# A graph stage whose loop turns over eight steps in place of four

## The chip, the core and the metric

The kernel runs on one core of a Trainium2 chip. The metric is device time in microseconds (us) of one execution; the figure that counts is the median of several executions. A profiled execution is a further one, taken with the hardware profiler on, and has a time of its own.

The core has five engines with an instruction stream each: TensorE (PE; its weight loads are shown as PEld), VectorE (DVE), ScalarE (ACT), GpSimd (POOL) and SyncE (SP). They wait for one another by semaphores alone. Names that end in q (PEldq, ACTq) in a view are the sequencer of that engine, which reads the stream, computes register values, waits and branches.

## What is computed

Two layers over 64 graphs of 256 nodes with 256 features, all in float32. Cut to what matters:

```
# layer 0
x = x + graph_conv(layernorm(x), adj, W, b)          # normalised adjacency, relu
x = x + (shared MLP + 2 of 4 small experts)(layernorm(x))
# layer 1
x = x + graph_conv(layernorm(x), adj + eye, W, b) * nodemask
x = x + (2 of 8 experts, 256 x 256 gelu MLPs)(layernorm(x))
```

The first three lines work graph by graph. The last sends each token to two experts.

## The kernel before

Instruction streams are written by hand, one block per engine (`block.sync`, `block.scalar`, `block.vector`, `block.gpsimd`, `block.tensor`). There are two stages.

**Graph stage.** The 64 graphs go in 32 pairs (`PAIRS`), 512 tokens each. One step k of each engine works on several pairs at once, as a software pipeline: pair k takes its first graph convolution (jobs `Z0`, `M0`), pair k-1 the shared MLP and the four small experts (`xT1`, `GL`, `S1`, `E1`, `EP`, `O1`), pair k-2 its second graph convolution (`Z1`, `M1`), pair k-3 its last layer norm (`xT3`) and pair k-4 the router (`RL`, `POS`) that decides where its tokens are written; GpSimd writes the rows of pair k-5 to memory. So there are `STEPS` = 36 steps, 0 to 35. A float32 product is split in a high and a low part and made with three matmuls (`mm3`, L1385, L1386, L1387).

On TensorE a step begins with the router product `RL` (L1496) and the transposes `xT1` of pair k-1 (L1397, out of `xnB`), then `Z0` (L1385 to L1387, out of `ATh`, `xhA` and `xlA`), and ends with the output product `O1` (`gated_out`, L1582 and L1385 to L1387). Buffers that outlive a step (`x`, `pay`, `idx`, `dsc`, `ATh`, `ATl`) stand in rings of four (`RING`), so that the step number modulo four is the slot; the adjacency stands in a ring of two.

**The loop of the graph stage.** `over_steps` (L337) lays out the steps for each engine in the same way: steps 0 to 4 in line, then a hardware loop `Fori` (L341) whose body holds four steps, turned six times (steps 5 to 28), then steps 29 to 35 in line. A step is named by a triple n: the loop's register (or None), the steps in a turn, and its number in the first turn. The wait values follow from it: `val`, `adj_value`, `x_value` and `scatter_value` give register x (counts per turn) + constant. No barrier stands at the end of a turn: the engines meet by the same semaphores as within one. Of the six branches of an engine five are taken, at the seams in front of steps 9, 13, 17, 21 and 25, and the sixth falls through to step 29.

**Expert stage.** 272 tiles of 128 tokens go in units of two (`over_units`, L369), in two loops of their own (L371 and L379) of 16 units a turn. SP gathers the units into a ring of eight, TensorE transposes and multiplies, GpSimd sends the rows back.

Of the kernel before, what the change touches and what calls it, by code (L numbers as in the profile page):

```python
# [21 lines left out]
PAIRS = GRAPHS // 2  # L22
RING = 4
# [71 lines left out]
def build(nc, a, out):  # L95
# [5 lines left out]
    with ctx:  # L101
# [230 lines left out]

        STEPS = PAIRS + RING
        FIRST = RING + 1
        TURNS = (PAIRS - 1 - FIRST) // RING

        def over_steps(eng, step):  # L337

            for k in range(FIRST):
                step((None, 0, k))  # L340
            with eng.Fori(0, TURNS) as j:  # L341
                for u in range(RING):
                    step((j, RING, FIRST + u))
            for k in range(FIRST + TURNS * RING, STEPS):
                step((None, 0, k))

        def adj_value(n):
# [1 line left out]
            return 16 * (n[2] // 2) + 16 if n[1] == 0 else n[0] * (16 * n[1] // 2) + 16 * (n[2] // 2) + 16  # L349

        def x_value(n):
            return 16 * (n[2] // RING) + 16 if n[1] == 0 else n[0] * 16 + 16 * (n[2] // RING) + 16

        def scatter_value(n):

            each = 2 * T * 16
            return each * (n[2] // RING) + each if n[1] == 0 else n[0] * each + each * (n[2] // RING) + each

        def active(n):
            return n[1] != 0 or 0 <= n[2] < PAIRS  # L360
# [41 lines left out]
        def _(sp):  # L402
# [52 lines left out]
            def step(k):  # L455
# [17 lines left out]
                if k[1] == 0 and k[2] == 1:  # L473
                    spare_rows()

            over_steps(sp, step)

            sp.wait_ge(counts_ready, 1)
# [34 lines left out]
        def _(act):  # L513
# [79 lines left out]
            def step(k):  # L593
# [27 lines left out]
                if D_:  # L621
                    if d[1] != 0 or d[2] >= RING:
                        act.wait_ge(scattered[slot(d)], scatter_value(d))
                    norm(d, "3", x[slot(d)], pay[slot(d)])
# [75 lines left out]
            degrees((None, 0, 0))  # L700

            over_steps(act, step)

# [46 lines left out]
        def _(dve):  # L751
# [265 lines left out]
            def row_scales(n):  # L1017

                s = slot(n)
                dve.wait_ge(rstd_ready["3"], val(n, 1, 1))  # L1020
                if n[1] != 0 or n[2] >= RING:
                    dve.wait_ge(scattered[s], scatter_value(n))
                V.scalar_tensor_tensor(out=pay[s][:, :, D + 3:D + 4], in0=mv["3"][:, :, 1:2], scalar=LN_EPS, in1=rs["3"][:, 0:T].unsqueeze(2),
                                       op0=ALU.add, op1=ALU.mult).then_inc(row_scaled, 1)
                V.tensor_copy(pay[s][:, :, D + 4:D + 5], mv["3"][:, :, 0:1])
                dve.wait_ge(row_scaled, val(n, 2, 1))
                V.tensor_scalar(pay[s][:, :, D + 3:D + 4], pay[s][:, :, D + 3:D + 4], 1.0, None, ALU.add).then_inc(row_scaled, 1)

            def step(k):
# [67 lines left out]
                if starts(k):  # L1097
                    dve.wait_ge(x_loaded[slot(nxt)], x_value(nxt))
                    stats(nxt, "0", x[slot(nxt)])
                    degree_factors(nxt)  # L1100
# [65 lines left out]
            split_low(0)  # L1166

            over_steps(dve, step)

            dve.wait_ge(idx_ready, PAIRS)  # L1170
# [536 lines left out]
```

## Time and profile before

| what | us |
|---|---|
| time, median of 3 executions | 1912.15 |
| lowest and highest of them | 1910.86, 1916.37 |
| the profiled execution's own time | 1920.5 |
| its span, first to last instruction | 1918.7 |
| graph stage, step 5 to step 29 by the `xT1` transposes of TensorE | 208.01 to 1118.81 |

The page of the profile gives busy time per engine, the span in forty slices, DMA queues, the chain that ended last, and the costliest groups of instructions. The timeline lists instructions in order of time with the idle time ahead of each and what ended it; "issue" stands where the engine waited for nothing that the profile shows. The view of one line lists all instructions of a line of the kernel, those of the sequencers too, with the shortest, median and longest duration. [...]

### The profile page before, as it was taken

Reading aid. Unit: us, or ns where it says so; the run is one execution under the profiler, and the core shown is the slowest. Engines: PE = TensorE matmul, PEld = TensorE weight load, DVE = VectorE, ACT = ScalarE, POOL = GpSimd, SP = SyncE. Lnnn points to the kernel's source line nnn. Section 1 sums busy time; section 2 is a strip of 40 time slices with the busy share of each in tenths; the row PEclk is TensorE's granted clock in tenths of the full one; section 3 lists DMA queues with packets and bytes.
Section 4 is the critical chain, followed back from the end, with each engine's and each line's share of the span. In section 5 each row is a group of like instructions: output and inputs, shape, how many; then the busy total and the mean of one; then the engine's idle time right before and its main releaser. Section 6 shows DMA issues by size and latency. Waiting matters only on the chain.

```text
span 1918.7 us, 43985 instructions
## 1 busy us (share of the span) xinstructions
PE 1796.4 (94%) x12967; PEld 1663.4 (87%) x12968; DVE 1389.0 (72%) x4252; ACT 1219.4 (64%) x2553; POOL 1051.3 (55%) x1344
## 2 busy tenths in 40 slices
PE   4699999999999999999999999975999999999997
PEld 3589899889889889898898999863999999999997
DVE  4688889898898888889988888768555555333332
ACT  3566777677777677767766777542565656555564
POOL 2432556555556565656555555535344444777777
PEclk8899999999999999999999999985999999999999
DMA  4301111211121122112111211033344434677775
GB/s 109 90 1 45 46 46 54 82 46 46 55 81 46 47 60 75 46 46 84 51 47 48 86 46 35 32 125 116 120 126 125 127 122 147 120 130 126 124 129 68
DMA packets 125283, 151.21 MB, mean 79 GB/s; under 512 B 17904, under 2 KB 112667, under 8 KB 125085
## 3 DMA queue, kind: packets, MB, share of 16 engines
q1 hardware_dynamic: 84902, 79.92, 15.7%
q0 software_dynamic: 38784, 67.82, 14.4%
q8 instruction: 96, 1.57, 0.3%
q10 hardware_dynamic: 1402, 1.08, 0.2%
q14 instruction: 99, 0.81, 0.2%
HBM read 76.69 MB, written 74.15 MB: 79 GB/s over the span
## 4 chain that ended last, share of the span: by engine, by line
PE 63%; DVE 17%; ACT 10%; issue 6%; POOL 3%; DMA 0%; ACTq 0%; SPq 0%; DVEq 0%; POOLq 0%
PE bank L1385 17%; PE bank L1387 16%; PE bank L1386 16%; PE bank L1609 6%; DVE st L798 3%; ACT xnA L555 3%; ACT xnB L555 2%; PE bank L1628 2%; DVE xlA L774 2%; ACT xhA L533 2%; PE bank L1397 1%; DVE hl L761 1%; ACT ATh L523 1%; DVE x L781 1%; PE bank L1516 1%
## 5 line engine op out<-in xcount | busy, mean ns | idle before, releaser
L1324 POOL DMA_INDIRECT routed<-pay,idx x248 | 253.6, 1023 | 87.4 <-issue 87.4
L1275 POOL TENSOR_TENSOR vp<-mv,ln_eps 128x4 f32<-128x4 f32 x128 | 25.7, 201 | 485.2 <-DVE mv L803 485.2
L1357 POOL DMA_INDIRECT out<-ysb,isel x136 | 211.7, 1557 | 68.3 <-issue 50.2
L1229 DVE TENSOR_TENSOR hTl<-bank,hTh 128x512 fp32r<-128x512 f32 x136 | 94.1, 692 | 200.3 <-ACT hTh L718 200.3
L1354 POOL DMA_INDIRECT out<-ysb,isel x136 | 134.0, 985 | 170.5 <-DVE ysb L1239 145.6
L718 ACT ACTIVATE hTh<-bank 128x512 fp32r<-128x512 f32 x136 | 81.3, 598 | 219.6 <-PE bank L1609 219.6
L1279 POOL TENSOR_TENSOR rs<-vp,minus_half 128x4 f32<-128x4 f32 (+1 forms) x128 | 171.1, 1337 | 17.7 <-DVE vp L813 10.2
L798 DVE BATCH_NORM_STATS2 st<-x 128x6 f32<-128x256 f32 x512 | 178.1, 409 | 2.5 <-DMA x<-in_x 2.4
L1385 PE MATMUL bank<-w1h,gTh 128*128 x544 | 166.4, 306 | 0.4
L1223 DVE SCALAR_TENSOR_TENSOR gTl<-bank,gTh 128x512 fp32r<-128x512 f32 x136 | 94.0, 691 | 99.0 <-ACT gTh L708 97.7
L1385 PE MATMUL bank<-xThB,w0h 128*128 128x512 f32 x384 | 161.2, 420 | 1.5 <-DVE hl L761 1.1
L1387 PE MATMUL bank<-w1h,gTl 128*128 x544 | 154.9, 285 | 0.0
L1386 PE MATMUL bank<-w1l,gTh 128*128 x544 | 154.7, 284 | 0.0
L1385 PE MATMUL bank<-w1h,hTh 128*128 x544 | 153.7, 283 | 0.0
L1386 PE MATMUL bank<-w1l,hTh 128*128 x544 | 153.7, 282 | 0.0
L1387 PE MATMUL bank<-w1h,hTl 128*128 x544 | 153.5, 282 | 0.0
L1387 PE MATMUL bank<-xThB,w0l 128*128 128x512 f32 x384 | 152.0, 396 | 0.0
L1386 PE MATMUL bank<-xTlB,w0h 128*128 128x512 f32 x384 | 151.8, 395 | 0.0
L761 DVE SCALAR_TENSOR_TENSOR hl<-bank,hh 128x512 fp32r<-128x512 f32 x192 | 128.8, 679 | 11.2 <-ACT hh L523 11.1
L523 ACT ACTIVATE hh<-bank 128x512 fp32r<-128x512 f32 x192 | 112.0, 597 | 36.8 <-PE bank L1387 36.7
L547 ACT ACTIVATE bank<-bank,dsc 128x256 f32<-128x256 f32 x256 | 100.4, 441 | 34.3 <-PE bank L1387 34.3
L1385 PE MATMUL bank<-ATh,xhA 128*128 128x256 f32 x256 | 87.1, 340 | 24.5 <-DVE xlA L774 17.0
(264 smaller groups left out, 6681.0 us busy)
## 6 DMA issues: line engine op xcount, KB each, us to landing
g<-routed SPq DMA_DIRECT2D x272, 130.5 KB, 2.4
adj<-in_adj SPq DMA_DIRECT2D x31, 512.0 KB, 5.6
x<-in_x SPq DMA_DIRECT2D x31, 512.0 KB
out<-ysb,isel POOLq DMA_INDIRECT x272, 3.6
routed<-cst SPq DMA_DIRECT2D x32, 130.5 KB, 5.1
routed<-pay,idx POOLq DMA_INDIRECT x256, 4.5
w1l<-in_w SPq DMA_DIRECT2D x16, 256.0 KB, 5.9
adj<-in_adj ACTq DMA_DIRECT2D x1, 512.0 KB, 5.1
```

The source lines that it names most:

```text
L523: nc.scalar.activation(dst, ps[BANK[job]][:, :], func).then_inc(hi_done[BANK[job]], 1)
L547: ins = nc.scalar.activation(half, half, ACT.Relu, scale=d[:, t:t + 1])
L761: ins = V.scalar_tensor_tensor(out=dst, in0=bank[:, :], scalar=0.0, in1=hi, op0=op, op1=ALU.subtract)
L798: ins = V.bn_stats(st[q][:, t, :], src[:, t, :])
L1279: G.tensor_tensor(rs[q][:, 0:cols], vp[q][:, 0:cols], minus_half[:, 0:cols], ALU.pow).then_inc(pow_ready[q], 1)
L1324: G.indirect_dma_start(out=routed[i], out_offset=bass.IndirectOffsetOnAxis(ap=idx[s][:, i, t:t + 1], axis=0), in_=pay[s][:, t, :], in_offs ...
L1354: G.indirect_dma_start(out=out, out_offset=at, in_=ysb[q][:, i, :], in_offset=None, bounds_check=TOK - 1, oob_is_err=False).then_inc(retur ...
L1357: G.indirect_dma_start(out=out, out_offset=at, in_=ysb[q][:, i, :], in_offset=None, bounds_check=TOK - 1, oob_is_err=False, compute_op=ALU ...
L1385: mm(o, left[0], right[0], start=start, stop=False)
L1386: mm(o, left[0], right[1], start=False, stop=False)
L1387: return mm(o, left[1], right[0], start=False, stop=stop)
L1609: ins = turn(ps[bank][:, c0:c0 + P], src(i, k), ident)
```

## The change

The loop's body holds eight steps (`LAP`, twice `RING`), and the loop turns three times in place of six. Steps 5 to 28 are still those in the loop, steps 0 to 4 and 29 to 35 still stand in line, and every step is what it was. The rings of buffers keep their four slots; `x_value` and `scatter_value` count two uses of a slot per turn in place of one, by the steps in a turn that stand in the triple.

```diff
         STEPS = PAIRS + RING
         FIRST = RING + 1
-        TURNS = (PAIRS - 1 - FIRST) // RING
+        LAP = 2 * RING
+        TURNS = (PAIRS - 1 - FIRST) // LAP
...
             with eng.Fori(0, TURNS) as j:
-                for u in range(RING):
-                    step((j, RING, FIRST + u))
-            for k in range(FIRST + TURNS * RING, STEPS):
+                for u in range(LAP):
+                    step((j, LAP, FIRST + u))
+            for k in range(FIRST + TURNS * LAP, STEPS):
                 step((None, 0, k))
...
         def x_value(n):
-            return 16 * (n[2] // RING) + 16 if n[1] == 0 else n[0] * 16 + 16 * (n[2] // RING) + 16
+            return 16 * (n[2] // RING) + 16 if n[1] == 0 else n[0] * (16 * n[1] // RING) + 16 * (n[2] // RING) + 16
...
-            return each * (n[2] // RING) + each if n[1] == 0 else n[0] * each + each * (n[2] // RING) + each
+            return each * (n[2] // RING) + each if n[1] == 0 else n[0] * (each * n[1] // RING) + each * (n[2] // RING) + each
```

All lines of the changed kernel behind L334 are one higher. The loop's branches are taken twice per engine, in front of steps 13 and 21; the seams in front of steps 9, 17 and 25 lie inside a turn.

TensorE, the end of the fourth step of a turn and the beginning of the next, before:

```order
L1386 MATMUL bank<-w0l,hh 128x256
L1387 MATMUL bank<-w0h,hl 128x256
L341 REGISTER_ALU
L341 COMPARE_AND_BRANCH
L1496 MATMUL bank<-rW,xT 128x8 x8
L1397 MATMUL bank<-cst,xnB 128x128 x8
L1385 MATMUL bank<-ATh,xhA 128x256
```

The same place now (the last `O1` product, then `RL` and the transposes):

```order
L1387 MATMUL bank<-w0l,hh 128x256
L1388 MATMUL bank<-w0h,hl 128x256
L1379 REGISTER_ALU
L1497 MATMUL bank<-rW,xT 128x8 x8
L1375 REGISTER_ALU
L1398 MATMUL bank<-cst,xnB 128x128 x8
L1404 REGISTER_ALU
```

The branch is gone from here, and what remains between the last product of one step and the router product of the next is one register addition, which gives a wait its value. (What stands behind the branch before is the code in line of step 29; the taken branch goes to the loop's top, which also begins with `RL`.)

GpSimd at the same place, before: the four passes that add the identity to the adjacency (L1304 to L1309), the branch, and then the code of step 29.

```order
L1307 TENSOR_TENSOR loop_tmp<-loop_tmp,ATh 128x512
L1309 TENSOR_TENSOR ATl<-loop_tmp,ATl 128x512
L341 REGISTER_ALU
L341 COMPARE_AND_BRANCH
L1275 TENSOR_TENSOR vp<-mv,ln_eps 128x4
L1279 TENSOR_TENSOR rs<-vp,minus_half 128x4
```

And now, inside a turn:

```order
L1308 TENSOR_TENSOR loop_tmp<-loop_tmp,ATh 128x512
L1310 TENSOR_TENSOR ATl<-loop_tmp,ATl 128x512
L1276 TENSOR_TENSOR vp<-mv,ln_eps 128x4
L1280 TENSOR_TENSOR rs<-vp,minus_half 128x4
```

Step follows step with no branch between them; no instruction of a step has changed its place.

## Rows read from the trace of the kernel before

**Rows 1.** The page's first part: busy time, share of the span, instructions.
```profile
PE 1796.4 (94%) x12967; PEld 1663.4 (87%) x12968; DVE 1389.0 (72%) x4252; ACT 1219.4 (64%) x2553; POOL 1051.3 (55%) x1344
```
**Rows 2.** TensorE's timeline (start, length, line, idle before) at steps 9, 13, 29.
```profile
358.87 3.37 PE L1496 MATMUL bank<-rW,xT 128*128 128x8 f32 x16 [2.02 <-issue]
...
509.10 0.28 PE L1387 MATMUL bank<-w0h,hl 128*128 128x256 f32 x1
511.10 2.13 PE L1496 MATMUL bank<-rW,xT 128*128 128x8 f32 x16 [1.73 <-issue]
...
1117.11 1.85 PE L1496 MATMUL bank<-rW,xT 128*128 128x8 f32 x16
```
**Rows 3.** Line L1496 on TensorE, 322 to 1117 us: what ended its idle time.
```profile
  issue: 8.5, 5
```
**Rows 4.** Line L341, 506 to 515 us: duration min/median/max, first and last start.
```profile
L341 ACTq COMPARE_BRANCH  x1: 45/45/45, 509.3 to 509.3; - x1
L341 POOLq COMPARE_BRANCH  x1: 53/53/53, 510.0 to 510.0; - x1
L341 POOLq FUSED_REGOPS  x1: 50/50/50, 510.3 to 510.3; - x1
...
L341 DVEq COMPARE_BRANCH  x1: 63/63/63, 511.3 to 511.3; - x1
L341 ACTq FUSED_REGOPS  x1: 50/50/50, 512.0 to 512.0; - x1
L341 DVEq FUSED_REGOPS  x1: 63/63/63, 514.4 to 514.4; - x1
```
**Rows 5.** TensorE's branches at L341 and L371, whole execution.
```profile
L341 PEldq COMPARE_BRANCH  x6: 83/3350/3772, 354.7 to 1115.1; - x6
...
L371 PEldq COMPARE_BRANCH  x4: 76/218/242, 1410.3 to 1610.4; - x4
```
**Rows 6.** TensorE's timeline: the `xT1` transposes of steps 4, 5, 8, 27, 28, 29.
```profile
169.85 1.07 PE L1397 MATMUL bank<-cst,xnB 128*128 128x128 f32 x8
...
208.01 1.07 PE L1397 MATMUL bank<-cst,xnB 128*128 128x128 f32 x8
...
320.11 1.07 PE L1397 MATMUL bank<-cst,xnB 128*128 128x128 f32 x8
...
1043.56 1.07 PE L1397 MATMUL bank<-cst,xnB 128*128 128x128 f32 x8
...
1081.97 1.07 PE L1397 MATMUL bank<-cst,xnB 128*128 128x128 f32 x8
...
1118.81 1.07 PE L1397 MATMUL bank<-cst,xnB 128*128 128x128 f32 x8
```
**Rows 7.** Stretches: length, PE busy (x), PEclk, DMA share, GB/s.
```profile
513.00:663.00 150.00, 147.22 (x1035) 0.99 0.19 58
663.00:817.00 154.00, 151.28 (x1041) 0.97 0.19 57
1043.00:1082.00 39.00, 38.54 (x267) 0.96 0.18 56
1082.00:1118.00 36.00, 35.70 (x254) 1.00 0.19 60
```
**Rows 8.** Stretches, one turn of L341 and of L371: PE, PEld, DVE, ACT, POOL.
```profile
507.20:657.80 150.60, 147.60 (x1038) 134.84 (x1037) 132.85 (x445) 108.03 (x234) 86.42 (x133) 0.99 0.19 58
1410.30:1476.80 66.50, 65.39 (x547) 63.99 (x546) 38.44 (x81) 40.50 (x80) 31.52 (x32) 1.00 0.41 125
```
**Rows 9.** Timelines of GpSimd and VectorE behind the seam at step 13.
```profile
518.31 0.20 POOL L1275 TENSOR_TENSOR vp<-mv,ln_eps 128x4 f32<-128x4 f32 x1 [7.06 <-DVE mv L803]
...
514.85 0.69 DVE L767 SCALAR_TENSOR_TENSOR xTlB<-bank,xThB 128x512 fp32r<-128x512 f32 x1 [1.91 <-ACT xThB L528]
```
**Rows 10.** TensorE's timeline: the first `Z0` matmul of step 8.
```profile
321.57 0.57 PE L1385 MATMUL bank<-ATh,xhA 128*128 128x256 f32 x1 [0.39 <-DVE xlA L774]
```
**Rows 11.** The page's third part, an instruction queue: packets, MB, share of 16 engines.
```profile
q8 instruction: 96, 1.57, 0.3%
```

## The prediction, made before the changed kernel ran

> **What bounds the kernel now.** I read the page first: TensorE is busy 94% of the span, VectorE 72% [rows 1], so a change pays where it closes a hole in TensorE or lets it run faster. Then TensorE's timeline at the seams of the graph loop. At a taken seam the last `O1` matmul of step 12 starts at 509.10 and lasts 0.28, and the first router matmul starts at 511.10, after 1.73 us of idleness that ends by "issue": no data was missing. At the seam that isn't taken, step 29, the same matmul follows at 1117.11 with no idle time in its row [rows 2]. Over the five taken seams these holes are 8.5 us, 1.70 each [rows 3]. The view of L341 says what TensorE does there: its branch takes 83 ns where it falls through, up to 3772 ns, median 3350, in the others [rows 5]; the matmuls that are already queued cover about half of that, the rest is the hole. The code behind the branch has to be brought in again, from the instruction queue that the page shows [rows 11]. The loop of the expert stage doesn't have this: its branches take at most 242 ns [rows 5], with 547 matmuls and 546 weight loads in a turn where the graph loop has 1038 and 1037 [rows 8].
>
> [...]
>
> **What the change removes.** Three of the five taken branches on each engine. TensorE's turn was already too long to be held, so at eight steps it neither loses nor gains in kind: seams 13 and 21 stall as before, seams 9, 17 and 25 become straight code. Straight code costs no hole: steps 5 to 8 of the first turn run through code met for the first time, and the matmuls of a step do so in steps 0 to 4 too.
>
> What a removed seam is worth I take from the pace, not from the hole alone, because the hole isn't idle time that vanishes clean. Three things surround it. First, the router matmuls behind it are longer: 2.13 us at step 13 and 3.37 at step 9, against 1.85 at step 29 [rows 2]. Second, in a step without seam TensorE waits 0.39 us for VectorE's `xlA` in front of `Z0` [rows 10]; behind a seam VectorE has caught up, so this wait returns. Third, the granted clock: it falls for a while at the head of some steps. In the stretch without seams steps 27 and 28 have 0.96 and 1.00 [rows 7] and last 38.41 and 36.84 us [rows 6], so a step with a fall costs 1.57 more. Turn 13 to 16 has 0.99 over four steps, turn 17 to 20 has 0.97 [rows 7]: with seams there are falls as well, about as many.
>
> So: four steps without a seam, 4 to 8, take 320.11 - 169.85 = 150.26 us; two others, 27 and 28, take 75.25, which is 150.50 for four [rows 6]. The 24 steps of the loop take 1118.81 - 208.01 = 910.80 with five seams [rows 6]. Without any they would take 6 x 150.26 = 901.56, or 903.0 by the other pair. The five seams cost 9.24 us, or 7.8: 1.85 or 1.56 each. I take the first, which is measured over four steps in a row and so holds two falls and two rests of the clock. Three seams fewer: **-5.5 us**.
>
> Bounds for the same term: from below the hole less the wait that returns, 1.70 - 0.39 = 1.31, three times 3.9. From above the dearest seam, that of step 9: hole 2.02 plus 3.37 - 1.85 = 1.52 of longer router matmuls, 3.54, three times 10.6. The pace lies nearest to the lower end, and it is the one that contains all three effects.
>
> **What it adds and moves.** Every engine's loop gets twice the code; the instructions executed are the same but for three register additions, three branches and a few register products per engine, on sequencers that run ahead (those shown take 45 to 63 ns [rows 4]); nothing on the path. The sums in the wait values are made by the same one addition per wait. No DMA moves past another: SP's loads, GpSimd's scatters and all semaphores keep their order.
>
> The other engines at a seam: ScalarE's branch is at 509.3, and its next sequencer instruction at 512.0, 2.7 us later; VectorE's 511.3 and 514.4, 3.1 later; GpSimd's 510.0 and 510.3, so GpSimd's turn is held and the two others' are not [rows 4]. GpSimd's turn doubles, from 133 engine instructions to 266, which is more than the 234 with which ScalarE already pauses [rows 8, 4]. So I expect GpSimd to pause about 2.7 us at each of the two seams left. It costs nothing: behind a seam its first work waits 7.06 us for VectorE's statistics [rows 9]; if that cover were gone, two pauses would be 5.4 us, and then the gain would be eaten. VectorE's and ScalarE's pauses lie beside TensorE's: VectorE resumes at 514.4 and then waits for ScalarE's `xThB` until 514.85 [rows 4, 9], and that waits for TensorE's transposes. With three seams fewer, they only shrink.
>
> [...]
>
> **The sum.** The profiled execution takes 1920.5 us with a span of 1918.7; the graph stage's end passes on in full, since the expert stage's weights are asked for by TensorE's last `O1`. 1920.5 - 5.5 = 1915.0 for a profiled execution. The runs without profiler have a median of 1912.15, 0.4% less; the same saving gives **1906.6 us**, 0.29% less. That stands right at what a measurement of this kernel can tell from no change, 0.3% or 5.7 us, and so the chances of "faster" and "same" come out nearly equal.
>
> **Rivals.**
> *The gain comes back as waits for VectorE.* A seam gives VectorE time to catch up; it is busy 132.85 of 150.6 us in a turn [rows 8]. If without it the wait of 0.39 us grew by 0.5 per step over the steps without rest, twelve such steps would eat 6 us: 1912. Against it: 17.7 us of VectorE's turn are free, and the stretch of steps 4 to 8 has a steady pace.
> *The clock falls at every step* (the slower side). Seams put a rest in front of every fourth step; in the stretch without them falls come at every second step. Should they come at every one, 24 steps of 38.41 and two seams of 1.85 make 925.5 in place of 910.8: +14.7, **1926.9**. It decides from 3.5 falls more than I count on (5.5 / 1.57), and is slower by over 0.3% from seven. For it: steps 17 to 20 have 0.97, lower than other turns. Against: step 28 follows 27 with a full 1.00 [rows 7].
> *The expert loops lose their hold.* All later code of TensorE moves by one turn. If the loops of L371 and L379 then refetched at their five taken branches, at 1.85 each: +9.2 - 5.5 = +3.7, 1915.9. Against: a turn there is about half of the graph loop's and its branches cost 0.24 at most.
> That the change does nothing, because the hole sits somewhere else than at the branch, is excluded by step 29, which has the branch and no hole.
>
> **How the numbers follow.** The sum with its spread from 3.9 to 10.6 gets 0.86; it lies on the border, so 0.46 of that goes to faster by over 0.3% and 0.40 to within. The waits for VectorE 0.06 (same), the clock 0.05 (slower), the expert loops 0.03 (two thirds same). Faster 0.46, same 0.48, slower 0.06. The range: 1912.15 - 10.6 = 1901.6 at one end, 1912 of the first rival at the other; I leave the tails out: 1902 to 1911.8.
>
> **What would show it.** Right: two taken branches of over 3 us on TensorE at L342, holes ahead of L1497 only at steps 13 and 21, some 3.4 us in all; 24 steps in about 905 us; steps 9, 17 and 25 with 36.8 or 38.4 us ahead of them. GpSimd's next sequencer instruction about 2.7 us behind its branch, with the wait for statistics still there. Wrong: holes at other places of the longer turn; more waits for `xlA`; a granted clock below 0.98 over the loop; branches of over 1 us at L372 and L380.

## The result, and the profile after

| | before | after |
|---|---|---|
| median, 18 executions each | 1917.32 us | 1908.29 us |
| lowest and highest | 1909.88, 1922.49 | 1902.66, 1914.80 |
| ratio after to before | | 0.9956, 95% interval 0.9944 to 0.9967 |
| span of the profiled execution | 1918.7 us | 1905.1 us |

By the ratio the kernel is 8.4 us faster (0.0044 of 1917.3), with 6.3 to 10.7 for the interval; the two medians differ by 9.0. The forecast was 5.5 us.

The same work is done, 12967 matmuls as before, with 92 packets on the instruction queue q8 in place of 96 [rows 11]. TensorE's timeline at step 9, which now lies inside a turn, and at step 13, which is still behind a taken branch (start, length, line, idle before):

```profile
202.24 1.07 PE L1398 MATMUL bank<-cst,xnB 128*128 128x128 f32 x8
...
351.05 1.85 PE L1497 MATMUL bank<-rW,xT 128*128 128x8 f32 x16
...
354.11 0.38 PE L1386 MATMUL bank<-ATh,xhA 128*128 128x256 f32 x1 [0.29 <-DVE xlA L775]
...
501.14 0.28 PE L1388 MATMUL bank<-w0h,hl 128*128 128x256 f32 x1
503.41 3.01 PE L1497 MATMUL bank<-rW,xT 128*128 128x8 f32 x16 [1.99 <-issue]
...
1110.44 1.07 PE L1398 MATMUL bank<-cst,xnB 128*128 128x128 f32 x8
```

At step 9 the router product has no idle time ahead of it, where it had 2.02 us [rows 2], and the wait for `xlA` is back with 0.29 us. At step 13 the hole is there as before. What ended the idle time ahead of L1497 over 316 to 1109 us, and TensorE's branches:

```profile
  issue: 3.5, 2
```
```profile
L342 PEldq COMPARE_BRANCH  x3: 83/3340/3781, 499.3 to 1106.7; - x3
...
L372 PEldq COMPARE_BRANCH  x4: 76/220/249, 1397.3 to 1596.8; - x4
```

Two holes, 3.5 us together, in place of five with 8.5 [rows 3]; two dear branches, as dear as before [rows 5]. The branches of the expert loop stay at 0.25 us or less. Line L342 behind the branch in front of step 13:

```profile
L342 POOLq COMPARE_BRANCH  x1: 53/53/53, 501.9 to 501.9; - x1
...
L342 POOLq FUSED_REGOPS  x1: 50/50/50, 504.5 to 504.5; - x1
```

GpSimd, which went on after 0.3 us before [rows 4], now pauses 2.6 us, like ScalarE (its branch is at 501.2, its next sequencer instruction at 503.8). And the waits of GpSimd from 500 to 518 us (total, times, longest):

```profile
POOL vp L1276 <- DVE mv L804: 8.4, 1, 8.4
```

The pause lies inside a wait that is no shorter than before (7.06 [rows 9]), and costs nothing.

Steps 5 to 29 take 1110.44 - 202.24 = 908.20 us, against 910.80 before [rows 6]. So of the 13.6 us between the two profiled spans only 2.6 lie in the loop. The rest lies where no step was changed: step 5 is reached at 202.24 in place of 208.01, and from step 29 to the end it takes 794.7 in place of 799.9. Two single executions don't give the size of the change here; that needs the timed runs, and more than one trace.

### The profile page after: what moved, and what is told of

It reads as the page before. It is cut to its first block, busy times and chain, and to the rows that moved or that the text cites. A ratio compares the mean times of both kernels' runs of the same rounds, so it can differ in the third digit from the quotient of the medians.

```text
span 1905.1 us, 43835 instructions
## 1 busy us (share of the span) xinstructions
PE 1793.0 (94%) x12967; PEld 1658.5 (87%) x12968; DVE 1389.0 (73%) x4252; ACT 1218.5 (64%) x2553; POOL 1047.2 (55%) x1344
## 4 chain that ended last, share of the span: by engine, by line
PE 66%; DVE 15%; ACT 10%; issue 5%; POOL 2%; DMA 0%; ACTq 0%; SPq 0%; DVEq 0%; POOLq 0%
PE bank L1386 18%; PE bank L1388 17%; PE bank L1387 17%; PE bank L1610 6%; ACT xnA L556 3%; DVE xlA L775 3%; ACT xnB L556 3%; DVE st L799 2%; PE bank L1629 2%; ACT xhA L534 2%; ACT ATh L524 1%; PE bank L1398 1%; PE bank L1517 1%; PE bank L1516 1%; DVE hl L762 1%
## 5 line engine op out<-in xcount | busy, mean ns | idle before, releaser
L1280 POOL TENSOR_TENSOR rs<-vp,minus_half 128x4 f32<-128x4 f32 (+1 forms) x128 | 170.9, 1335 | 18.1 <-DVE vp L814 10.6
```

Of the source, the lines that this page charges most:

```text
L1280: G.tensor_tensor(rs[q][:, 0:cols], vp[q][:, 0:cols], minus_half[:, 0:cols], ALU.pow).then_inc(pow_ready[q], 1)
```

## The experiments

**The theory**: the price is that of a taken seam of TensorE: its target has to be brought in again, TensorE runs dry, and the clock falls around the hole. **Rivals**: the pauses of the other engines; the place to which the longer loop moves the code behind it; a clock that falls at every step without the rest that a seam gives; a price of branching as such.

### Dose: four, one and no taken seam

One taken seam, a turn of twelve steps:

```diff
-        LAP = 2 * RING
+        LAP = 3 * RING
```

> A turn of twelve steps, two turns, one taken seam per engine (in front of step 17) in place of five. Seam theory: what counts is the number of taken seams of TensorE, at a fixed price each. At the price of the prediction (1.85 us) four fewer give -7.4 us, ratio 0.9961; at the price that the changed kernel's 8.4 us for three would give (2.8 us) -11.2 us, 0.9942. Rival, position: 5.5 us of the changed kernel's gain belong to three seams and the other 2.9 us come once, from the place to which the longer loop moves all later code: -7.4 - 2.9 = -10.3 us, 0.9946.

None, one turn of 24 steps:

```diff
-        LAP = 2 * RING
+        LAP = 6 * RING
```

> A turn of 24 steps, one turn, no taken seam. Seam theory: five seams fewer, -9.2 us at 1.85 each (0.9952) or -14.0 us at 2.8 each (0.9927); no hole ahead of the router product at any step, and the branch at L342 falls through. Rival, position: -9.2 - 2.9 = -12.1 us (0.9937). Rival, clock: without any rest the granted clock falls at every step: slower than before, about 1.003.

Four, with code as long as that of the changed kernel:

```diff
-        FIRST = RING + 1
-        LAP = 2 * RING
+        FIRST = 2 * RING + 1
+        LAP = RING
```

> The turn has four steps again, but the loop begins at step 9, five turns, four taken seams (in front of steps 13, 17, 21, 25). Its code is as long as that of the kernel with eight steps in a turn, so all later code stands at the same place. Seam theory: one seam fewer, -1.85 us (0.9990), or -2.8 us (0.9985). Rival, position: -1.85 - 2.9 = -4.8 us (0.9975).

| taken seams of TensorE | ratio to before | 95% interval | saved, us | per seam removed, us |
|---|---|---|---|---|
| 4 (loop from step 9) | 0.9976 | 0.9960 to 0.9992 | 4.6 | 4.6 (1.5 to 7.7) |
| 2 (the change) | 0.9956 | 0.9944 to 0.9967 | 8.4 | 2.8 (2.1 to 3.6) |
| 1 (turn of 12) | 0.9933 | 0.9915 to 0.9951 | 12.8 | 3.2 (2.3 to 4.1) |
| 0 (turn of 24) | 0.9890 | 0.9867 to 0.9913 | 21.1 | 4.2 (3.3 to 5.1) |

The time falls with each seam, and a single price, some 3.3 to 3.6 us, lies in all four intervals. A price of 1.85 lies in that of the first row alone. The last row is a miss of the expectation: none of its figures (9.2 and 14.0 by seams, 12.1 by position) reaches the interval, 16.7 to 25.5 us. The loop without a taken seam is the fastest version that does the whole work, 1895.25 us. Its one branch at L342 falls through in 81 ns, and its 24 steps end at:

```profile
201.72 1.07 PE L1398 MATMUL bank<-cst,xnB 128*128 128x128 f32 x8
...
1099.75 1.07 PE L1398 MATMUL bank<-cst,xnB 128*128 128x128 f32 x8
```

That is 898.0 us for 24 steps without a seam; the prediction had 901.6, from four steps. The clock rival falls: nothing got slower without seams. For the position rival the third kernel's ratio alone decides little, since its interval holds both 2.8 and 4.8 us. The traces speak against it, without settling it: from step 29 to the end the four executions with TensorE's code as long as before take 797.1 to 799.9 us (mean 798.4), the four with it as long as in the changed kernel 794.7 to 798.6 (mean 797.4). That is 1.0 us by position, less than the spread of either, where the rival has 2.9.

### TensorE alone, and all but TensorE

```diff
-        LAP = 2 * RING
-        TURNS = (PAIRS - 1 - FIRST) // LAP
-
         def over_steps(eng, step):
...
+            LAP = RING * (2 if eng is nc.tensor else 1)
+            TURNS = (PAIRS - 1 - FIRST) // LAP
```

> TensorE alone turns over eight steps, the four other engines over four as before. Seam theory: the price is TensorE's refetch, so this has the whole gain of the changed kernel, ratio 0.9956 with 0.9944 to 0.9967; at steps 9, 17 and 25 there is no hole in TensorE though VectorE and ScalarE pause there. Rival, other engines: the pauses of ScalarE and VectorE behind their branches (2.7 and 3.1 us) carry part of the price; then TensorE waits at those steps for xThB or xlA, and the gain is half or less, 0.998 or more.

Measured: 0.9957, 0.9939 to 0.9974, the changed kernel's ratio. Behind the other engines' seam in front of step 9, TensorE's timeline and line L341 read:

```profile
351.06 1.85 PE L1496 MATMUL bank<-rW,xT 128*128 128x8 f32 x16
```
```profile
L341 ACTq COMPARE_BRANCH  x1: 54/54/54, 351.0 to 351.0; - x1
...
L341 ACTq FUSED_REGOPS  x1: 56/56/56, 353.6 to 353.6; - x1
```

ScalarE pauses 2.6 us there, and TensorE has no more than the wait for `xlA`, 0.29 us, at the head of the step; later in it one wait of 0.93 us stands, ahead of the first `S1` product, and at steps 17 and 25 not even that. The other way round, the two factors swapped:

```diff
+            LAP = RING * (1 if eng is nc.tensor else 2)
```

> TensorE turns over four steps as before, the four other engines over eight. Seam theory: TensorE keeps its five refetches and their holes ahead of the router product, so no change, ratio 0.999 to 1.001. Rival, other engines: part of the price of a seam is the pauses of ScalarE and VectorE; with three of five gone this gains 1 to 4 us (0.998 to 0.9995).

Measured: 0.9993, 0.9979 to 1.0006, no difference that can be told; the interval alone, up to 4.0 us of gain, still holds the rival. TensorE's idle time ahead of L1496, 316 to 1117 us:

```profile
  issue: 9.4, 5
```

Five holes, as before, and 917.9 us from step 5 to step 29, no less than the kernel before takes in any of its traces. What excludes the rival is the first of the two kernels: with TensorE alone turned over eight steps the interval ends at 0.9974, and the rival had 0.998 or more. The price is TensorE's.

### A turn short enough to be held

```diff
             def mm3(o, left, right, start, stop):
-                mm(o, left[0], right[0], start=start, stop=False)
-                mm(o, left[0], right[1], start=False, stop=False)
-                return mm(o, left[1], right[0], start=False, stop=stop)
+                return mm(o, left[0], right[0], start=start, stop=stop)
```

> The kernel before with one matmul in place of three in each split product (the two small products are left out), so a turn of four steps has about 540 matmuls and as many weight loads in place of 1038 and 1037, as many as a turn of the expert loops. Seam theory (the branch is dear because its target has to be brought in again): the branch of TensorE at L341 then takes 0.2 us like that at L371, no hole of 1.5 to 2 us by issue ahead of the router product. Rival (a taken branch of this loop costs that much whatever the turn's length): still 3.3 us per taken branch.

The two small products of each split product are left out. A turn of this kernel (333.4 to 483.4 us) has 541 matmuls and 542 weight loads in its table of stretches. TensorE's branches at L341, and, of the kernel before, the packets of queue q8 over 340 to 1080 us:

```profile
L341 PEldq COMPARE_BRANCH  x6: 76/210/238, 333.4 to 1081.5; - x6
```
```profile
q8 instruction: 49, 0.80, 0.4%
```

Same loop, same five taken branches, 0.24 us at most in place of 3.3 to 3.8, and no idle time by issue ahead of the router product (which says less here, as TensorE now waits for VectorE at many places). And over 340 to 1080 us, with four of the five seams in it, queue q8 brings no packet at all, where it brings 49 in the kernel before; the other instruction queue, q14, has 59 in both. The edit shortens TensorE's stream alone, so q8 carries TensorE's code, and the short turn isn't fetched again. In the kernel before q8 brings a packet at each seam: TensorE's branch in front of step 13 lasts from 507.2 to 510.7 us, and of the two packets over 506 to 512 one starts at 508.2 and takes 1.2 us, the other starts at 511.5. All five dear branches of that kernel have one that starts 0.9 to 1.1 us behind their own start; the branch that falls through, at 1115.1, has none before 1119.3. Over 1412 to 1611 us, where the first expert loop turns with branches of 0.24 us at most [rows 5], q8 brings none either. It isn't branching that is dear, but a target that has to be brought in again. For TensorE a turn of 2075 matmuls and weight loads (1038 and 1037 [rows 8]) is brought in again and one of 1083 (541 and 542) isn't; where between the two the limit lies, no run shows. The other engines pause with fewer: ScalarE executes 318 instructions in a turn of four steps, waits and register work counted, with a pause of 2.7 us behind its branch [rows 4]; GpSimd goes on after 0.3 us with 170 of them and pauses 2.6 with 326.

### The kernel before and the changed one once more

> The kernel before once more, for another profiled execution. If the one that the prediction used was a typical one, steps 5 to 29 take 910.8 us within 1.5. If its granted clock was luckier than others', they take longer, 913 to 917, and then a seam is worth more than 1.85 us.

> The kernel before, a third profiled execution: steps 5 to 29 in 910.8 us within 1.5 if the first was typical, 913 to 917 if it was lucky.

> The changed kernel once more, for a second profiled execution. With two seams at 2.8 us on 901.6 us, steps 5 to 29 take about 907 us; the first profiled execution had 908.2. Rival, luck of the clock in single executions as large as the gain: anything from 902 to 913.

> The loop without a taken seam once more, for a second profiled execution. Steps 5 to 29 in 898 to 902 us; if the granted clock can stay up for several steps in a row where no seam disturbs it, as at steps 26 to 31 of the first execution, some stretch of steps of 36.9 us without a fall is seen again.

| steps 5 to 29, us, by execution | first | second | third | mean |
|---|---|---|---|---|
| before, five seams | 910.80 | 915.74 | 914.97 | 913.8 |
| the change, two seams | 908.20 | 905.07 | | 906.6 |
| no seam | 898.03 | 900.91 | | 899.5 |

The execution that the prediction used was a lucky one. By the means, three seams fewer are 7.2 us in the loop, which is inside the measured interval, and all five are 14.3, 2.9 each. The other traces, one for each kernel, lie beside these: five seams on TensorE and two on the others 917.9, four seams 907.8, two on TensorE and five on the others 908.6, one seam 903.7.

What a seam is made of, by the table of stretches (length, PE busy, PEclk; the granted clock of TensorE stands in the trace's records as 1.00 or as 0.50, 21 of each in the first execution of the kernel before), the second execution of the kernel before and the second without a seam:

```profile
206.00:1121.00 915.00, 898.42 (x6211) 0.97 0.18 57
202.00:1102.00 900.00, 892.35 (x6210) 0.98 0.18 58
```

In the loop TensorE is idle for 16.0, 16.6 and 17.0 us with five seams, and for 7.5 and 7.7 without: 1.8 us a seam. The remaining 1.1 are matmuls that take longer: in all 41.0, 51.2 and 47.8 us of the loop pass at a granted clock of 0.50 with five seams, 34.1 and 41.0 without, by the trace's record of the granted clock.

The second execution of the kernel before shows where the 5 us are, on TensorE's timeline at the seam in front of step 13 and in the table of stretches (length, PE busy, PEclk, DMA share, GB/s):

```profile
507.52 2.92 PE L1496 MATMUL bank<-rW,xT 128*128 128x8 f32 x16 [1.54 <-issue]
```
```profile
469.00:507.00 38.00, 36.57 (x247) 0.96 0.18 58
507.50:510.30 2.80, 2.78 (x17) 0.63 0.04 12
510.30:514.00 3.70, 3.70 (x19) 0.50 0.01 2
```

The hole is no longer than before, 1.54 against 1.73 [rows 2]. But step 12 has had a fall of the clock at its head (0.96), the clock falls again inside the router product, which takes 2.92 us, and is at 0.50 up to the end of the last stretch, 514: the step from 469.19 to 510.30 takes 41.1 us where the first execution had 513.08 - 473.95 = 39.1. In that first execution step 12 had no fall:

```profile
474.00:511.00 37.00, 34.93 (x244) 1.00 0.18 59
```

No run shows what decides between the two patterns. Stretches of several steps without a fall come and go: steps 26 to 31 of the first execution of the 24-step turn have none, while the second has only three such steps in a row (29 to 31); the second execution of the change has six, steps 4 to 9 (1.00 over 169 to 390 us), and the kernel with four seams seven, steps 4 to 10 (1.00 over 165 to 420 us).

### The seam at another place

```diff
-            def step(k):
+            def step(k, parts=(0, 1)):
...
+                if 0 in parts:
...
                     experts_in(b, 1)
+                if 1 not in parts:
+                    return
...
-            over_steps(pe, step)
+            for k in range(FIRST):
+                step((None, 0, k))
+            step((None, 0, FIRST), (0,))
+            with pe.Fori(0, TURNS) as j:
+                for u in range(RING):
+                    step((j, RING, FIRST + u), (1,))
+                    step((j, RING, FIRST + u + 1), (0,))
+            step((None, 0, FIRST + TURNS * RING), (1,))
+            for k in range(FIRST + TURNS * RING + 1, STEPS):
+                step((None, 0, k))
```

> Turns of four steps and five taken seams as before, but on TensorE the seam stands inside the step, behind the experts' products E1e0 and E1e1 (twelve matmuls of 512 columns, 0.23 us from one to the next) in place of behind O1 (256 columns, 0.12 us). Seam theory: the refetch takes as long as before, a branch of some 3.3 us or more, but the matmuls already queued last 3 to 3.5 us in place of 1.8, so the hole shrinks from 1.7 to under 0.5 us and the clock doesn't fall for it: with 2.8 us a seam nearly the whole price of five comes back, -9 to -14 us, ratio 0.993 to 0.995. Rival, refetch as such (the price is paid wherever the branch stands): 0.999 to 1.001.

Measured: 1.0019, 1.0005 to 1.0033, a little slower. The branch, and TensorE's timeline at the second seam:

```profile
L1606 PEldq COMPARE_BRANCH  x6: 83/3930/4057, 372.7 to 1138.5; - x6
```
```profile
527.31 0.40 PE L1387 MATMUL bank<-xThB,w0l 128*128 128x512 f32 x1
529.81 0.19 PE L1538 MATMUL bank<-mb,tri_b 128*128 128x16 bf16 x1 [2.10 <-issue]
```

The expectation's premise missed. At the branch's start, 525.6, only eight matmuls are still to run, to 527.7, not twelve: the cover is 2.1 us in place of 3 to 3.5. And the branch takes 3.9 us at the median, at the long end of the 3.3 to 4.0 that the 31 dear branches behind `O1` take in the other kernels. So the holes didn't shrink; they are 2.0 us each, and the kernel is 3.6 us slower (1.0 to 6.3). That longer matmuls ahead of a seam can hide it was therefore not tried, as the hole was never hidden; what the run shows is that the price isn't tied to the place behind `O1`. Where the 3.6 us come from stays open.

## Why the prediction was right, and where it was off

*The mechanism* was right: a seam is dear because TensorE's code has to be brought in again (short turn, 0.24 in place of 3.3 us, and no packet on q8 over 340 to 1080 us, in place of 49), the two seams left keep their holes (3.5 us in all, 3.4 forecast), and straight code has no hole (no idle time ahead of L1497 at steps 9, 17 and 25).

*The rest of the edit* cost nothing, as forecast: GpSimd's new pause, 2.6 us against some 2.7, lies in a wait of 8.4; VectorE's and ScalarE's pauses carry no part that can be told (TensorE alone at eight steps has the whole gain, 0.9957; all but TensorE 0.9993); the return of the wait for `xlA` is 0.29 us against 0.39.

*The size* was off: 5.5 us forecast, 8.4 measured, with 6.3 at the lower end of the interval. The step that failed is the price of a seam from the pace, 910.80 - 901.56 over five, 1.85 us, where the loops give 2.9. Both of its terms were one execution's. The first: two more executions took 915.74 and 914.97. The second: the 24 steps without a seam took 898.0 and 900.9 in place of 901.6, and steps 4 to 8, from which it was worked out, took 147.8 us in each of the two further executions, not 150.26; by their own pace a seam would have come out at 5.8 and 5.7. So four steps are too few to price a seam by, in either direction. The remark beside it, that with seams there are about as many falls of the clock as without, holds in number (9, 10 and 9 in the loop with five seams, 10 and 12 without) but not in length: the fall at a seam lasts twice as long as the others, 6.8 us in place of 3.4, at three of the five seams of the first execution, and at all five in the two further ones. The upper bound, 3.54, came from the dearest seam, at step 9, the one of the first execution with a fall in the step ahead of it; 8.4 lies inside the bounds, 3.9 to 10.6.

*The forecast's class*: 1906.6 us was meant as 5.5 below 1912.15, just inside 0.3%. That it lies only 1.7 us from the measured 1908.29 is luck: the median before is 1917.32 over eighteen executions, 5.2 above that of the three the forecast started from, and the two errors, of the start and of the saving, offset each other. The measured gain is beyond 0.3% with its whole interval, if narrowly (0.9967), so of the two nearly equal chances, 0.48 for no change and 0.46 for faster, the second came true.

*The rivals*: waits for VectorE didn't grow (0.29 at step 9); the clock didn't fall at every step; the expert loops kept their hold (0.25 us). One sign was badly chosen: a clock below 0.98 over the loop was to speak against the forecast, yet the first execution after has 0.97 and the kernel is faster; two of the three executions before have 0.97 as well. One execution's mean can't carry that sign.

*What stays open*: the kernel with no taken seam gains 21.1 us, of which the loop shows 14.3. In its two traces step 5 is reached at 201.7, in the three of before at 205.7 to 208.0, though the code up to there is the same. The other traces say that this belongs to the execution and not to the loop: the changed kernel has 202.2 and 205.6, the one with five seams on TensorE and two on the others 201.8, the turn of twelve 208.2. Whether the rest of the 21.1 is chance of that kind or something that the longer loop brings, no run separates.

## What to carry to other kernels

Where the busiest engine runs a hardware loop, look at its branch: here a taken one took 3.3 us or more where the turn was too long to be held (some 2075 matmuls and weight loads or more) and 0.25 or less where it was held (at most 1095), and each taken branch fewer was worth the hole and the clock around it, some 3 us; so either shorten the turn until it is held or lengthen it until there are few of them. Price such a repeated stall from several executions: a pace from one trace carries the luck of the clock, here 5 us on 911, more than half of the change. Turn the engines separately to learn whose seam it is.

## What was not expected of the hardware

The hole isn't the whole price of a seam: of some 2.9 us in the loop 1.8 are TensorE's idleness and 1.1 are longer matmuls; behind the seam of step 13 the granted clock is 0.50 from 510.3 to 514.0 us in the second execution of the kernel before. And longer matmuls ahead of the branch gave it no more cover: behind its start eight of 512 columns were left to run (525.6 to 527.7 us), or some sixteen of 256 in the kernel before (507.2 to 509.4, at 0.12 us each), 2.1 and 2.2 us.
